# First attention of a two-layer attention and mixture-of-experts kernel: from two steps of four batches to one pipeline over batches

**Profiler page.** One profiled execution on the slowest core, in us unless ns is written; L12 is line 12 of the kernel. 1 busy time (PEld: TensorE's weight loads), 2 busy tenths in 40 slices (PEclk: granted clock), 3 DMA queues, 4 the chain that ended last, 5 costly groups with the idle time before them and its releaser, 6 DMA issues.

```text
span 1116.6 us, 17530 instructions
## 1 busy us (share of the span) xinstructions
PE 981.7 (88%) x6073; PEld 695.8 (62%) x6073; DVE 414.7 (37%) x922; ACT 282.6 (25%) x690; POOL 265.2 (24%) x313
## 2 busy tenths in 40 slices
PE   4386889998999999999999996999999999638992
PEld 2244533535777777677777765777777777427881
DVE  3444661233111111111111114577787767551112
ACT  1111100010122221222221221555555555501220
POOL 2111027600111111111211136534354321002012
PEclk9688789997999999999999998999999999958996
DMA  7852927003999999999999974212212120405884
GB/s 237 240 193 95 377 95 217 3 19 114 336 349 344 339 349 341 350 344 351 345 345 341 341 279 120 85 35 85 87 50 65 59 59 23 152 9 202 314 292 150
DMA packets 78305, 226.93 MB, mean 203 GB/s; under 512 B 10396, under 2 KB 14832, under 8 KB 77624
## 3 DMA queue, kind: packets, MB, share of 16 engines
q1 hardware_dynamic: 44320, 151.99, 39.3%
q0 software_dynamic: 12736, 34.90, 10.1%
q10 hardware_dynamic: 21208, 39.48, 9.9%
HBM read 187.20 MB, written 39.14 MB: 203 GB/s over the span
## 4 chain that ended last, share of the span: by engine, by line
PE 62%; POOL 8%; DVE 7%; issue 6%; DMA 4%; ACTq 2%; ACT 2%; POOLq 0%; DVEq 0%
PE ps L888 22%; PE ps L898 19%; PE ps L825 5%; PE ps L966 5%; PE ps L977 4%; POOL area_t L597 3%; PE ps L997 3%; ACTq L725 2%; DMA area_w<-in_ctxT 2%; PE ps L1004 2%; POOL clo_odd L614 2%; DMA area_q<-in_ctxT 1%; PE ps L1029 1%; POOL chi_odd L611 1%; POOL clo_even L614 1%
## 5 line engine op out<-in xcount | busy, mean ns | idle before, releaser
L888 PE MATMUL ps<-area_t,area_w 128*128 128x128 f32 (+1 forms) x2160 | 249.0, 276 | 0.0
L888 PEld LDWEIGHTS ps<-area_t,area_w 128*128 128x128 f32 (+1 forms) x2160 | 244.4, 184 | 0.7 <-issue 0.7
L898 PE MATMUL ps<-area_w,area_t 128*128 128x512 f32 (+1 forms) x480 | 219.6, 593 | 0.1
L1285 DVE COPY area_t<-ps 128x512 f32<-128x512 f32 x84 | 58.1, 691 | 375.7 <-PE ps L825 375.6
L571 POOL DMA_INDIRECT area_t<-xrows,idcur x84 | 79.5, 947 | 458.7 <-DVE idcur L1287 382.3
L898 PEld LDWEIGHTS ps<-area_w,area_t 128*128 128x128 f32 (+1 forms) x480 | 85.1, 191 | 76.8 <-issue 76.8
L685 ACT ACTIVATE area_t<-ps 128x512 f32<-128x512 f32 x80 | 47.8, 597 | 178.6 <-PE ps L898 178.6
L966 PE MATMUL ps<-area_h,area_s 128*128 128x448 f32 (+1 forms) x192 | 80.3, 580 | 8.2 <-DVE area_h L1403 7.7
L679 ACT ACTIVATE area_t<-ps 128x256 f32<-128x256 f32 x80 | 30.7, 383 | 214.9 <-PE ps L888 214.8
L825 PEld LDWEIGHTS ps<-ident,area_t 128*128 128x128 f32 (+1 forms) x360 | 46.1, 148 | 50.6 <-issue 47.9
L762 ACT ACTIVATE area_h<-ps,nmax 112x375 f32<-112x375 f32 x128 | 71.7, 573 | 0.1
(11 more groups left out here) (226 smaller groups left out, 1167.4 us busy)
## 6 DMA issues: line engine op xcount, KB each, us to landing
area_w<-in_w SPq DMA_DIRECT2D x70, 704.0 KB, 5.9
area_w<-in_w SPq DMA_DIRECT2D x70, 512.0 KB, 4.5
yrows<-area_t ACTq DMA_DIRECT2D x80, 256.0 KB, 5.7
area_w<-in_w2l SPq DMA_DIRECT2D x70, 192.0 KB, 6.2
yrows<-zeros ACTq DMA_DIRECT2D x1, 10752.0 KB, 30.3
area_w<-in_ctxT SPq DMA_DIRECT2D x12, 750.0 KB, 12.4
area_w<-in_gate SPq DMA_DIRECT2D x10, 704.0 KB, 4.2
area_w<-in_up SPq DMA_DIRECT2D x10, 704.0 KB, 5.6
```

The lines of the kernel that those rows point to most:

```text
L888: last = pe.matmul(bank[(2, 6)[n] + z][0:w, j * P:(j + 1) * P], w1[:, z, n, c * I + c0:c * I + c0 + w], xgT[:, z, c * P:(c + 1) * P], star ...
L898: last = pe.matmul(bank[4 + z], hT[0:w, z, j * P:(j + 1) * P], rhs, start=(j == 0), stop=(j == 2))
L1285: dve.tensor_copy(xgT[:, z, :], bank[z]).then_inc(L.s.xT_ready, 1)
```

**Starting point.**

| | before |
|---|---|
| median of three runs | 1118.97 us |
| the profiled execution | 1118.38 us, span 1116.6 us |
| TensorE (PE) busy | 981.7 us, 88% of the span |
| VectorE (DVE) busy | 414.7 us, 37% |
| ScalarE (ACT) busy | 282.6 us, 25% |
| GpSimd (POOL) busy | 265.2 us, 24% |
| DMA over the span | 226.93 MB, mean 203 GB/s |
| chain that ended last | PE 62%, POOL 8%, DVE 7%, issue 6%, DMA 4% |

**Task.**

```python
x = x + L0_xattn(layernorm(x), ctx, mask)     # scores = h @ ctx.T / sqrt(512); softmax; probs @ ctx
h = layernorm(x)
x = x + L0_ffn(h)      # router: top 6 of 64; each expert silu(h @ w1.T) @ w2.T, weighted
                       # shared: silu(g) * u @ shared_down.T, with g, u = split(h @ shared_gate_up.T)
x = x + L1_xattn(layernorm(x), ctx)           # 16 heads, int8 fake-quantised wq and wp
x = x + L1_ffn(layernorm(x))                  # 8 gated experts, one for each row
```

**Change tried.**

- The first attention becomes one loop over batches. In step i TensorE does the scores of batch i, the readout of batch i-1, the turning of the second norm of batch i-2, the turning of the rows of batch i+1 and of the probabilities of batch i, and the router of batch i-2. Each kind of product has its own bank or pair of banks: 0 turned rows, 1 and 2 scores, 3 turned probabilities, 4 and 5 readouts, 6 turned second norm, 7 logits.
- ScalarE copies the turned second norm straight into `xnT_all`, which the router now reads; the copy by VectorE is gone.
- The transposed contexts are loaded one by one by SyncE, with a semaphore for each of four buffers. The contexts are issued by ScalarE: the first four and a load of x for batches 2 to 7 ahead of all its other work, the later four inside the loop. The first x load holds two batches, not four.
- The zeros for the further tiles are stored by SyncE behind the shared weights, and no longer by ScalarE behind the attention.
- The first gate chunk of the shared expert stands ahead of the last batch's turning and router. The shared expert's inner order is changed: the turning of `wq` stands between the gate chunks of the second half, that of `wp` between its down products, and the reading of the ids and the first part of the scale behind its third down product. Three parts of the scale remain behind it.
- The routing semaphores of the two layers are shared (`routing`), and waits on them count to the layer's number plus one.

```diff
@@ SyncE @@
         @block.sync
         def _(sp):
-            sp.dma_start(x_all[:, 0:Z, :], a["x"][0:Z].rearrange("b s d -> s b d")).then_inc(s.x_loaded, 16)
+            def context_rows(b):
+                if b >= Z:
+                    sp.wait_ge(s.score_ps, b - Z + 1)
+                sp.dma_start(ctxT0[:, b % Z, :, :], a["ctxT"][b]).then_inc(s.ctxT_loaded[b % Z], 16)
+            sp.dma_start(x_all[:, 0:2, :], a["x"][0:2].rearrange("b s d -> s b d")).then_inc(s.x_loaded, 16)
+            context_rows(0)
             sp.dma_start(maskb[:].rearrange("p b m -> p (b m)"),
                          a["mask"].rearrange("(o b) m -> o (b m)", o=1).broadcast_to([S, B * M])).then_inc(s.mask_loaded, 16)
+            context_rows(1)
             sp.dma_start(gw0[:], a["gate_w"]).then_inc(s.gw_loaded, 16)
             sp.dma_start(gw1[:], a["router_w"]).then_inc(s.gw_loaded, 16)
-            for i in range(TURNS):
...
+            for b in range(2, B):
+                context_rows(b)
+            sp.dma_start(sgu[:], a["sgu"]).then_inc(s.sgu_loaded, 16)
+            sp.dma_start(sd[:, 0:5, :], a["sd"]).then_inc(s.sd_loaded, 16)
+            sp.dma_start(sd[0:64, 5, :], a["sdl"]).then_inc(s.sd_loaded, 16)
+            sp.wait_ge(s.const_ready, 1)
+            for L in layers:
+                sp.dma_start(L.yrows[L.E * P:L.NT * P, :].rearrange("(t p) d -> p t d", p=P),
+                             zeros[:].unsqueeze(1).broadcast_to([P, L.X, D])).then_inc(L.s.y_zeroed, 16)
             sp.wait_ge(s.read_ps, B)
...
@@ GpSimd @@
-            for n in range(2 * B):
-                rsqrt(n + 1, (Z if n < B else 0) + n % Z)
+            for n, (kind, b) in enumerate(FIRST_NORMS):
+                rsqrt(n + 1, (Z if kind == "x" else 0) + b % Z)
...
@@ ScalarE @@
-            act.dma_start(x_all[:, Z:B, :], a["x"][Z:B].rearrange("b s d -> s b d")).then_inc(s.later_x_loaded, 16)
+            def context(b):
+                if b >= Z:
+                    act.wait_ge(s.read_ps, b - Z + 1)
+                act.dma_start(cx[:, b % Z, :, :], a["ctx"][b].rearrange("(c p) d -> p c d", p=MP)).then_inc(s.ctx_loaded[b % Z], 16)
+            context(0)
+            act.dma_start(x_all[:, 2:B, :], a["x"][2:B].rearrange("b s d -> s b d")).then_inc(s.later_x_loaded, 16)
+            for b in range(1, Z):
+                context(b)
...
-            def turned_rows(i):
...
+            def turned_rows(b):
+                act.wait_ge(s.xaT_ps, b + 1)
+                if b >= 2:
+                    act.wait_ge(s.score_ps, b - 1)
+                act.activation(xaT[:, b % 2, :], bank[0][:, 0:DC * S], ACT.Copy).then_inc(s.xaT_ready, 1)
+            def exps0(b):
+                act.wait_ge(s.score_ready, b + 1)
+                act.activation(sc[:, b % 2, :], sc[:, b % 2, :], ACT.Exp, bias=negmax[:, b % Z:b % Z + 1],
+                               accum_out=psumrow[:, b % Z:b % Z + 1]).then_inc(s.prob_ready, 1)
+            def turned_probs(b):
+                act.wait_ge(s.probT_ps, b + 1)
+                if b >= 2:
+                    act.wait_ge(s.read_ps, b - 1)
+                act.activation(probT[:, b % 2, :, :].rearrange("p c t -> p (c t)"), bank[3][0:MP, 0:MC * S],
+                               ACT.Copy).then_inc(s.probT_ready, 1)
+            def keep_rows(b):
+                act.wait_ge(s.xn_ready, b + 1)
+                act.dma_start(L0.xrows[b * S:(b + 1) * S, :], xn[:, b % Z, :]).then_inc(L0.s.rows_stored, 16)
+                act.wait_ge(s.xnT_ps, b + 1)
+                act.activation(xnT_all[:, :, b * S:(b + 1) * S], bank[6][:, 0:DC * S].rearrange("p (c t) -> p c t", c=DC),
+                               ACT.Copy).then_inc(s.xnT_kept, 1)
             turned_rows(0)
-            for i in range(TURNS):
...
+            for i in range(B + 2):
+                if i < B:
+                    exps0(i)
+                if i >= 2:
+                    keep_rows(i - 2)
+                if i + 1 < B:
                     turned_rows(i + 1)
-                for z in range(Z):
...
+                if i < B:
+                    turned_probs(i)
+                if Z <= i + 3 < B:
+                    context(i + 3)
+                if i == 2:
+                    act.wait_ge(s.const_ready, 1)
+                    act.dma_start(idtab.rearrange("(t p) o -> t (p o)", p=P), zeros[0:L0.NT, 0:P]).then_inc(s.tab_zeroed, 16)
             weigh(L0)
...
-                    if h == 1 and n == 3:
-                        load_ids()
-
+            load_ids()
             act.wait_ge(s.wkv_loaded, 16)
...
@@ TensorE @@
+            def router0(b):
+                pe.wait_ge(s.xnT_kept, b + 1)
+                if b:
+                    pe.wait_ge(s.logits_taken, b)
                 for c in range(DC):
-                    last = pe.matmul(dst[0:S, 0:L.E], xnT[:, z, c * S:(c + 1) * S], L.gw[:, c, :], start=(c == 0), stop=(c == DC - 1))
-                last.then_inc(L.s.logits_ready, 1)
+                    last = pe.matmul(bank[7][0:S, 0:L0.E], xnT_all[:, c, b * S:(b + 1) * S], L0.gw[:, c, :], start=(c == 0), stop=(c == DC - 1))
+                last.then_inc(L0.s.logits_ready, 1)
...
-            def turn_rows(i):
...
+            def turn_rows(b):
+                pe.wait_ge(s.xa_ready, b + 1)
+                if b:
+                    pe.wait_ge(s.xaT_ready, b)
+                transposes(xa[:, b % Z, :], bank[0], DC, P).then_inc(s.xaT_ps, 1)
+            def context_scores(b):
+                pe.wait_ge(s.xaT_ready, b + 1)
+                pe.wait_ge(s.ctxT_loaded[b % Z], 16 * (b // Z + 1))
+                if b >= 2:
+                    pe.wait_ge(s.score_ready, b - 1)
+                for c in range(DC):
+                    last = pe.matmul(bank[1 + b % 2][0:S, 0:M], xaT[:, b % 2, c * S:(c + 1) * S], ctxT0[:, b % Z, c, :],
+                                     start=(c == 0), stop=(c == DC - 1))
+                last.then_inc(s.score_ps, 1)
+            def turn_probs(b):
+                pe.wait_ge(s.prob_ready, b + 1)
+                if b:
+                    pe.wait_ge(s.probT_ready, b)
+                transposes(sc[:, b % 2, :], bank[3][0:MP, :], MC, MP).then_inc(s.probT_ps, 1)
+            def readout(b):
+                pe.wait_ge(s.probT_ready, b + 1)
+                pe.wait_ge(s.ctx_loaded[b % Z], 16 * (b // Z + 1))
+                if b >= 2:
+                    pe.wait_ge(s.x1_ready, b - 1)
+                for c in range(MC):
+                    last = pe.matmul(bank[4 + b % 2][0:S, :], probT[:, b % 2, c, :], cx[:, b % Z, c, :], start=(c == 0), stop=(c == MC - 1))
+                last.then_inc(s.read_ps, 1)
+            def turn_normed(b):
+                pe.wait_ge(s.xn_ready, b + 1)
+                if b:
+                    pe.wait_ge(s.xnT_kept, b)
+                transposes(xn[:, b % Z, :], bank[6], DC, P).then_inc(s.xnT_ps, 1)
+            def shared_gate(h, n):
+                c0, w = SCH[n]
+                pe.wait_ge(s.hs_ready, FREE + len(SCH) * h + n - 1)
+                for g in range(2):
                     for c in range(DC):
-                        last = pe.matmul(bank[4 + z][0:S, 0:M], xaT[:, z, c * S:(c + 1) * S], ctxT0[:, z, c, :],
...
+                        last = pe.matmul(bank[2 * (n % 2) + g][0:w, 0:TH], sgu[:, c, g * SH + c0:g * SH + c0 + w],
+                                         xnT_all[:, c, h * TH:(h + 1) * TH], start=(c == 0), stop=(c == DC - 1))
+                    if g == 0 and h == 0 and n == 2:
+                        further_tiles(L0)
+                last.then_inc(s.gate_ps, 1)
             turn_rows(0)
-            context_scores(0)
-            for i in range(TURNS):
-                readouts(i)
-                if i + 1 < TURNS:
+            for i in range(B + 1):
+                if i < B:
+                    context_scores(i)
+                if i >= 1:
+                    readout(i - 1)
+                if i >= 2:
+                    turn_normed(i - 2)
+                if i + 1 < B:
                     turn_rows(i + 1)
-                    context_scores(i + 1)
-                routers(i)
+                if i < B:
+                    turn_probs(i)
+                if i >= 2:
+                    if i == 2:
+                        pe.wait_ge(s.gw_loaded, 32)
+                    router0(i - 2)
             pe.wait_ge(s.const_ready, 1)
-
-            pe.wait_ge(s.xnT_kept, B)
-            pe.wait_ge(s.logits_taken, TURNS)
             pe.wait_ge(s.sgu_loaded, 16)
-            pe.wait_ge(s.sd_loaded, 32)
+            pe.wait_ge(s.xaT_ready, B)
+            pe.wait_ge(s.score_ready, B)
+            shared_gate(0, 0)
+            turn_normed(B - 1)
+            router0(B - 1)
+            pe.wait_ge(s.logits_taken, B)
+            pe.wait_ge(s.probT_ready, B)
+            pe.wait_ge(s.x1_ready, B)
+            def turn_weights(n, o):
+                if o == 0:
+                    pe.wait_ge(s.wquant_ready, n + 1)
+                if n * DC + o >= 2:
```

(171 more changed lines are left out.)

252 lines of the change are left out of this document (61 added, 191 removed).

**Effect.** Change in run time: +1.5%.

The kernel became slower: 1139.20 us median (1134.63 to 1141.31, four runs) against 1118.56 us, a ratio of 1.0152 with a 95% interval of 1.0119 to 1.0185 (the two medians alone give 1.0185, the upper end of it). The profiled execution took 1138.48 us, its span is 1136.7 us; the span before was 1116.6 us. Of the four runs of a later kernel, that with both moves together, one took 1131.25 us at a mean granted clock of 0.899, where the others had 0.939 to 0.947; it counts in that kernel's median of 1109.66 us (1108.56 us without it) and not in its ratio.

A forecast was written before the change was run, and what follows sets the result against it. Up to the shared expert, order and loads were taken to hold TensorE, not its own work. A shared gate 23 us earlier, third chunk 20.5 us earlier, plus 5 us at the end: 25.5 us saved, 1093 us, range 1076 to 1105.

The forecast's parts named there:

- The step that failed: First attention's batch loop: later context issues should not hold ScalarE; eight steps of 8.2 us, gate at about 94 us.
- The pace of the pipeline: First attention's loop: scores 12.17/4, readout 12.42/4, turnings and router about 2 us, so about 8.2 us a batch.
- The start: Kernel start: context loads and x load precede ScalarE's first copy; ScalarE free at about 25 us, first scores at 26.5 us.
- The side remark: Kernel start: if ScalarE is not held there, the kernel takes about 1078 us and not 1093 us.
- The rival: Batch loop: context issues hold ScalarE about 6 us each, zero store slows last contexts; 12 us a batch, 1123 us; no own chance.
- Steps that held: Shared expert onward: third gate chunk near 117 us, 5 us saved before the first tile, expert tiles and later work unchanged.

The follow-up runs named there:

- both moves together: Changed kernel with the zero store behind the loads of wq, bq and bk, and context issues spread over the loop: 1109.66 us, ratio 0.9865 to the kernel before.

**Why the prediction was wrong.**

The forecast was 1093 us, 25.5 us faster; the kernel took 1139.2 us, 1.5% slower (ratio 1.0152, 1.0119 to 1.0185).

- **Main cause.** The change puts a store of 12 MB of zeros on SyncE's queue behind the shared expert's weights, so that its bytes move from about 72 us on, in the middle of the new pipeline. It takes DMA time from ScalarE's queue, which feeds the pipeline its contexts and carries the stores of normalised rows. With the zero store alone moved behind the attention the kernel took 1116.7 us in place of 1139.2 us, 22.5 us less (ratios to the kernel before of 0.994 and 1.0152), and the shared gate started 23.1 us earlier (115.4 us and not 138.5 us); before the change it started at 117.4 us. That is more than the whole loss against the kernel before, but only about half of the miss: the gate was forecast at 94 us, and with the zero store moved away it still started 21.4 us later than that.
- **The step that failed** said that later context issues find a nearly empty queue and do not hold ScalarE, and counted eight steps of 8.2 us to a shared gate at 94 us. Half of it is true as far as it goes: in the changed kernel a context load issued in the loop takes ScalarE 0.27 to 1.05 us. But the queue was not empty, for it drained slowly, and the short stores issued behind the loads held ScalarE for 17.76, 10.60 and 8.49 us. The step priced ScalarE's queue as if it had the DMA engines to itself. From first scores to gate there were 105.5 us (138.53 - 33.01) where 67.5 were counted; 35.0 us of this are four waits of TensorE for ScalarE's and VectorE's part. With the zero store behind the attention 17.2 us of waits remain, so 17.8 us are the zeros' and 17.2 us belong to the second hold, named below.
- **The pace of the pipeline** was sized well, even with room: with the zero store behind the attention, and once the weights have landed, a batch takes 7.16 us, against the 8.2 us counted. A further part of the loop's length is clock: behind the waits the granted clock was 0.50 (from 70 to 85, 105 to 110 and 120 to 125 us), the 1.2 GHz level, and a batch of scores took 4.22 us and not 2.73 us.
- **The start** was a true mechanism, mis-sized: four context loads and one of x ahead of ScalarE's first copy were to hold it until 25 us; they held it until 31.1 us, and the first scores came at 33.0 us, not 26.5 us. (Before the change the scores began at 19.46 us; the forecast calls this TensorE's first multiplying, but it had turned rows from 9.38 us on.) The side remark that 15 us more would be saved without this hold was wrong. With the context issues spread over the loop the first scores came at 8.9 us, yet the kernel took 1133.9 us, only 5.3 us less; and with the zero store behind the attention in both kernels, spreading them took it from 1116.7 to 1109.7 us (ratios of 0.994 and 0.9865), not by 15 us. The rows of x for the third batch, on the same queue behind the first context, then set the start, as VectorE's wait of 16.77 us for them shows in the latter.
- **The rival**, that each context issue holds ScalarE in the loop too and the zero store slows the last contexts, named the right side and nearly the right price, 12 us a batch where it was 105.5 / 8 = 13.2 us, but for another reason. It let each context issue hold ScalarE for 6 us in the loop; those issues were short in the changed kernel (6.05 and 12.63 us came up only for two issues near the start, with the contexts spread over the loop). It did name the zero store, as an extra; that was the largest single cause, and it should have had a term of its own: 12 MB at the 409 GB/s that the trace shows with it running are about 30 us of all DMA engines.
- **The second hold** nobody counted is the load of the shared weights, on SyncE's queue and now beside the contexts. It remains with the zeros moved behind the attention (17.18 us of waiting). With the context issues spread as well, it held ScalarE for 16.33 us. With the weights then loaded only after the sixth readout that hold was 6.11 us and the gate started at 109.4 us, not 106.5 us, for a wait of 14.9 us of VectorE for a row store came up beside the weights instead; with the id table cleared behind the loop in place of that, it was 13.08 us, on the next row store. So the larger part of it is the weights'; the 6.11 us have no shown cause. With the zero store behind the attention and the context issues spread, the kernel took 1109.7 us (ratio 0.9865, 0.9816 to 0.9914); either further move left it at 1108.6 us.
- **Steps that held.** From the gate's start to its third chunk 23 us were expected (choosing now starts behind the first chunk), and 23.6 us were measured (138.53 to 162.11 us) where it had been 20.4 us. From the third chunk to the first expert tile 5 us were to be saved by turning weights between products; it went from 128.56 to 122.79 us, 5.8 us less. The tiles and all behind them kept their length within 1.5 us.

Part of this stays open. The first of the four waits (12.08 us, from 60 to 72 us) falls while SyncE's queue moves packets of 14 KB on average, so the weights and hardly yet the zeros, which come in packets of 2 KB; but no kernel was run in which the zeros stay and the weights move. And VectorE's waits for stores (19.78 us, until 120.72 us) have a second reason in the code: the fifth and later batches wait for a count that all row stores so far have landed, the one just issued included, where only the one four batches back must have; a kernel with a looser wait was not tried.

**What to carry to other kernels.**

When transfers are spread over two queues, draw up for each stretch what the other queue moves then, in bytes and in packet size, and give the pipeline's own queue only what is left; a large store with no deadline belongs behind the pipeline, not at the place where its engine happens to be free. An engine that computes and also issues is held by whatever short store stands behind slow loads, so look at the whole queue and not at the load alone. A saving at the start is worth only the distance to the next input that comes late: list the landing time of every load that the first steps need before pricing one of them.

**What the runs showed of the hardware that was not expected.**

- Contexts alone move at about 117 to 127 GB/s, with a DMA share of 0.33, where the other queue is empty. The Trainium skill, "DMA: Bandwidth & Descriptors", section "Why a DMA increments its semaphore by 16 and not by 1", says that a transfer runs on the largest number of engines up to 16 that divides the outer dimension of both of its sides. By an estimate from that page the 125 partitions of a context give 5 of 16 engines, 0.31, and the trace agrees (0.33).
- Two queues do not share by bytes: beside weights in packets of 12 KB on average, the 2 KB packets of the context queue got 0.19 MB of 4.15 MB in 12 us (16 GB/s). Beside zeros in packets of 2 KB it got 68 GB/s, more than half of its 117 GB/s alone.
- A queue with context loads still ahead holds even a store of 53 KB: it took ScalarE 17.76 us to issue in the loop, and 0.24 us when it stood behind the loop.
